# Thirteen tables looked up and thirteen gathered, with two pauses of GpSimd at the slot products

**Trace summary.** The page is one execution under the profiler, slowest core; times in us unless marked ns, Lnnn a source line. Parts: engine busy times, 40 slices in busy tenths (PEclk is TensorE's granted clock), DMA queues, the critical chain, the costliest instruction groups (busy, mean ns, idle before and its releaser), DMA issues.

```text
span 131.5 us, 3431 instructions
## 1 busy us (share of the span) xinstructions
PE 100.8 (77%) x1510; PEld 84.7 (64%) x1510; DVE 65.1 (50%) x111; ACT 53.9 (41%) x82; POOL 66.2 (50%) x66
## 2 busy tenths in 40 slices
PE   6999599999999999821112189962179999999994
PEld 6778377888888888511101178941067898899791
DVE  2699969899899978300000007330015454641511
ACT  4496999593976704000000003900102660571311
POOL 3878888888788878777777102778500000000000
PEclk9999999999999999995555558997557999999999
DMA  3899999996111112122122000212100000000000
GB/s 63 259 295 420 379 401 429 389 382 251 51 42 40 45 45 60 40 60 59 41 60 56 24 0 0 57 42 60 47 12 0 0 0 0 0 0 0 0 0 1
DMA packets 4093, 13.51 MB, mean 103 GB/s; under 512 B 1331, under 2 KB 1333, under 8 KB 3574
## 3 DMA queue, kind: packets, MB, share of 16 engines
q1 hardware_dynamic: 2162, 9.48, 19.6%
q0 software_dynamic: 1920, 3.94, 10.8%
q10 hardware_dynamic: 4, 0.00, 0.0%
HBM read 13.42 MB, written 0.00 MB: 102 GB/s over the span
## 4 chain that ended last, share of the span: by engine, by line
PE 76%; issue 21%; ACT 1%; DVE 0%
PE bank L373 16%; PE bank L410 13%; PE prod L404 12%; PE prod L373 11%; PE bank L520 6%; PE bank L382 5%; PE bank L323 4%; PE prod L429 3%; PE bank L327 3%; PE bank L443 2%; PE bank L436 1%; ACT pairs L733 1%; PE bank L417 0%; PE prod L417 0%; DVE h L634 0%
## 5 line engine op out<-in xcount | busy, mean ns | idle before, releaser
L315 POOL DMA_INDIRECT emb<-in_tbl,ids_sb x60 | 65.6, 1093 | 27.6 <-issue 17.7
L404 PE MATMUL prod<-xT 128*27 128x27 f32 x1024 | 16.2, 208 | 24.6 <-issue 24.6
L540 DVE TENSOR_SCALAR mask<-ids_h,ids_sb 128x1024 fp32r<-128x1024 int16 (+1 forms) x46 | 30.5, 701 | 4.0 <-issue 1.7
L404 PEld LDWEIGHTS prod<-xT 128*27 128x27 f32 x1024 | 13.5, 120 | 27.5 <-issue 27.0
L612 DVE STREAM_TRANSPOSE inter_s<-prod 128x288 f32<-128x288 f32 (+1 forms) x8 | 4.6, 612 | 31.1 <-PE prod L404 31.1
L373 PE MATMUL bank<-mask,high 128*128 128x512 f32 x46 | 15.2, 394 | 0.0
L373 PE MATMUL bank<-mask,low 128*128 128x512 f32 x46 | 15.0, 390 | 0.0
L730 ACT COPY pairs_s<-inter_s 128x117 f32<-128x117 f32 x8 | 2.3, 292 | 29.0 <-DVE inter_s L612 27.7
L410 PE MATMUL bank<-pairs,w_sb 117*128 117x128 f32 x96 | 11.8, 279 | 0.4
L410 PEld LDWEIGHTS bank<-pairs,w_sb 117*128 117x128 f32 x96 | 11.0, 192 | 1.1 <-ACT pairs L733 1.0
L549 DVE TENSOR_TENSOR low<-table,high 128x1024 fp32r<-128x1024 f32 (+1 forms) x9 | 11.7, 1305 | 0.1
(11 more groups left out here) (55 smaller groups left out, 108.8 us busy)
## 6 DMA issues: line engine op xcount, KB each, us to landing
table<-in_resident SPq DMA_DIRECT2D x2, 1024.0 KB, 12.3
w_sb<-in_weights SPq DMA_DIRECT2D x1, 1792.0 KB
table<-in_resident SPq DMA_DIRECT2D x1, 1280.0 KB
table<-in_resident SPq DMA_DIRECT2D x4, 256.0 KB
table<-in_resident SPq DMA_DIRECT2D x2, 512.0 KB
emb<-in_tbl,ids_sb POOLq DMA_INDIRECT x60
ids_h<-in_other_ids SPq DMA_DIRECT2D x1, 896.0 KB
table<-in_resident SPq DMA_DIRECT2D x1, 640.0 KB
```

What stands on the lines that cost most here:

```text
L315: nc.gpsimd.indirect_dma_start(out=rows(t, c), out_offset=None, in_=gathered[c], in_offset=bass.IndirectOffsetOnAxis(ap=ids_sb[:, i:i + 1] ...
L404: mm = nc.tensor.matmul(prod[SLOT_PITCH * q:SLOT_PITCH * q + SLOTS, i, 0:SLOTS], x, x, start=True, stop=True)
L540: nc.vector.tensor_scalar(made(step)[:, 0:n, :], ids_h[:, 2 * b:2 * b + n, :], col_sb[:, row:row + 1], None, ALU.is_equal).then_inc(s_mask, 1)
```

**Starting point.**

| what | value |
| --- | --- |
| time, median of 3 runs | 105.31 us (104.97 to 106.49) |
| profiled execution, from its first to its last instruction (span) | 131.5 us |
| TensorE busy | 100.8 us (77%) |
| VectorE, ScalarE, GpSimd busy | 65.1, 53.9, 66.2 us |
| chain that ended last | TensorE 76%, issue 21%, ScalarE 1% |
| 60 indirect gathers on GpSimd | 65.6 us, 1093 ns each |
| mean granted TensorE clock | 0.883 |

**Computes.**

```python
e = jnp.stack([tbl_0[ids[:, 0]], ..., tbl_25[ids[:, 25]]], axis=1)
combined = jnp.concatenate((dense_features[:, None, :], e), axis=1)    # 512 x 27 x 128
interactions = jnp.einsum('bfd,bgd->bfg', combined, combined)
z = jnp.concatenate((dense_features, interactions[:, iu, ju]), axis=1)  # upper triangle, 351
h = jnp.concatenate([z, r_dense_features], axis=1)                      # 512 x 607
h = jnp.maximum(h @ W_top1 + b_top1, 0.0)                               # 512 wide
h = jnp.maximum(h @ W_top2 + b_top2, 0.0)                               # 256 wide
y = h @ W_top3
```

**Modification.** Thirteen tables are resident instead of 11, so 13 instead of 15 are gathered, in groups of 4, 3, 3 and 3. The gathered rows have columns of their own for every tile, and the gathers no longer wait for transposes (`s_tr`). Instead GpSimd waits ahead of tile 3's second group until the slot products of tile 0 are done, and ahead of its third group until those of tile 1 are. To make room, the buffers of the later stages lie in the memory of the loaded tables. The order of ScalarE's copies ahead of the first tile is fitted to 13 tables.

```diff
-RESIDENT = 11
+RESIDENT = 13
 GATHERED = TABLES - RESIDENT
...
-GROUPS = [(0, 4), (4, 4), (8, 4), (12, 3)]
+GROUPS = [(0, 4), (4, 3), (7, 3), (10, 3)]
...
+PAUSES = {(3, 1): 1, (3, 2): 2}
...
-ON_ACT = [(5,), (2, 4), (0,), (0,), (0,), ()]
+ON_ACT = [(5,), (2, 4), (0,), (0,), (0,), (0,), ()]
...
-        emb = sb("emb", [P, 2 * GATHERED, D])
+        emb = sb("emb", [P, TILES * GATHERED, D])
...
+        after_tables = table[:].rearrange("p b n -> p (b n)")
+        sizes = (SLOTS * (ROW_PITCH + 1) + 1, K_TILES * K_PAIRS, K_TILES * P, HID1, HID2)
+        begins = [sum(sizes[:i]) for i in range(len(sizes) + 1)]
+        inter_s, pairs_s, pairs, h1, h2 = [after_tables[:, begins[i]:begins[i + 1]] for i in range(len(sizes))]
...
-        look_banks = [l1_bank, half_bank, l1_bank, half_bank, l1_bank, [y_bank]]
+        look_banks = [l1_bank, half_bank, l1_bank, half_bank, l1_bank, half_bank, [y_bank]]
...
-            return emb[:, t % 2 * GATHERED + c, :]
+            return emb[:, t * GATHERED + c, :]
...
             for t in range(TILES):
                 for g, (first, n) in enumerate(GROUPS):
-                    if t >= 2:
-
-                        pool.wait_ge(s_tr, NG * (t - 2) + g + 1)
+                    if (t, g) in PAUSES:
+
+                        pool.wait_ge(s_prod, PAUSES[t, g])
                     for c in range(first, first + n):
...
-            act.wait_ge(s_known, 8)
-            nc.scalar.copy(*pack_known(0, 0, 9))
-            keep(4)
             act.wait_ge(s_known, 10)
-            nc.scalar.copy(*pack_known(0, 9, 2)).then_inc(s_ready, 1)
+            nc.scalar.copy(*pack_known(0, 0, 11))
+            keep(5)
+            act.wait_ge(s_known, 12)
+            nc.scalar.copy(*pack_known(0, 11, 2)).then_inc(s_ready, 1)
```

More of the change, by code:

```diff
@@ L123, in build @@
         xT = sb("xT", [D, MATMULS, QUADS, SLOT_PITCH])
-        inter_s = sb("inter_s", [P, SLOTS * (ROW_PITCH + 1) + 1])
-        pairs_s = sb("pairs_s", [P, K_TILES, K_PAIRS])
-        pairs = sb("pairs", [P, K_TILES, P])
         w_sb = sb("w_sb", [P, W_END])
         w1_sum = sb("w1_sum", [P, HID1])
-        h1 = sb("h1", [P, HID1 // P, P])
-        h2 = sb("h2", [P, HID2 // P, P])
         table_load = sb("table_load", [1, 2])
+        after_tables = table[:].rearrange("p b n -> p (b n)")
+        sizes = (SLOTS * (ROW_PITCH + 1) + 1, K_TILES * K_PAIRS, K_TILES * P, HID1, HID2)
+        begins = [sum(sizes[:i]) for i in range(len(sizes) + 1)]
+        inter_s, pairs_s, pairs, h1, h2 = [after_tables[:, begins[i]:begins[i + 1]] for i in range(len(sizes))]
+        pairs_s = pairs_s.rearrange("s (k i) -> s k i", k=K_TILES)
+        pairs = pairs.rearrange("i (k s) -> i k s", k=K_TILES)
+        h1 = h1.rearrange("i (n s) -> i n s", s=P)
+        h2 = h2.rearrange("i (n s) -> i n s", s=P)
         y_row = sb("y_row", [1, BATCH])
@@ L164, in build @@
         s_w = sem("s_w")
-        s_gather = [[sem(f"s_gather{i}_{g}") for g in range(NG)] for i in range(2)]
+        s_gather = [[sem(f"s_gather{t}_{g}") for g in range(NG)] for t in range(TILES)]
         s_first = sem("s_first")
@@ L317, in _ @@
                             in_offset=bass.IndirectOffsetOnAxis(ap=ids_sb[:, i:i + 1], axis=0),
-                        ).then_inc(s_gather[t % 2][g], 16)
+                        ).then_inc(s_gather[t][g], 16)
         @block.tensor
@@ L395, in turn_later @@
                         pe.wait_ge(s_pack[g - T_BANKS], t + 1)
-                    pe.wait_ge(s_gather[t % 2][g], 16 * (t // 2 + 1) * GROUPS[g][1])
+                    pe.wait_ge(s_gather[t][g], 16 * GROUPS[g][1])
                     turn(t, g)
@@ L712, in _ @@
                 upper_parts(b + 2)
-                pack_first(b)
+                if b < NG:
+                    pack_first(b)
                 for k in ON_ACT[b + 2]:
```

**Outcome.** Run time went up by 4.2%.

The kernel after takes 109.66 us (median, 109.22 to 110.04), the kernel before 105.35 us: a ratio of 1.042, 95% interval 1.038 to 1.046, so 4.3 us slower.

What follows compares the result with a forecast made beforehand. TensorE was taken to bound the kernel where the change acts: 99.8 us without stalls plus 8.3 us of net work gives 108.1 us if all 5.5 us of stall come back, 113.6 if none; forecast 110.5 us, range 104.5 to 114.

Steps and rivals of the forecast that it cites:

- The cost of the look-ups: TensorE's path ahead of the first slot product: two more looked-up tables add 40 matmuls of 0.2273 us, 9.1 us.
- The net work on the path: Added look-ups less saved transposes on TensorE's path: grows by about 8.3 us.
- The stall that comes back: Slot products waiting while GpSimd gathers: the pauses end the overlap and return at most some 5.5 us.
- The bound of 5.5 us: Slot products: at most some 5.5 us of the unprofiled 105.31 us can be stall, against 99.8 us without stalls.
- a span of 99.8 us: Whole run without stalls: 54.87 us to the first product, three tiles of 10.93 us, 12.1 us for the last.
- What gives it back: Slot products beside GpSimd's gathers: the two pauses end that overlap and can remove the stall, at most some 5.5 us.
- The transposes: Two fewer per tile, about 0.1 us each, 0.9 us over four tiles, partly taken back by ScalarE's longer copy.
- The room of GpSimd: GpSimd: 52 gathers at 1.25 us end well ahead of the last tile's need, even with pauses.
- The way to a faster kernel: Look-ups faster without the profiler, some 10 us of real stall, ending at 103 us; chance 0.1 of over 2% faster.

**Why the prediction was right, and which step of it failed.**

The forecast was 110.5 us and slower; 109.66 us was measured. The main cause is the look-up of two more tables, ahead of the first slot product on TensorE, which begins 8.8 us later for it. About half comes back: 4.1 us because fewer gathers run beside the slot products, and 0.6 us from fewer transposes.

**The cost of the look-ups: right.** It was put at 40 matmuls of 0.2273 us, 9.1 us. In the chains the last look-up groups take 13.64 us for 60 matmuls before and 9.10 + 9.07 + 4.54 = 22.71 us for 100 after: 9.07 us more, at an unchanged 0.227 us each. With one transpose fewer in two groups, and some hundredths earlier, the first slot product moves from 54.79 to 63.57 us, by 8.8 us. With 11 looked-up and 15 gathered tables put back into the changed kernel (with their groups of gathers and order of copies), and all else of the change kept, it took 105.31 us against 109.66 us: the time of the kernel before, so the tables are the cause. The net work on the path, look-ups less transposes, was put at 8.3 us and came out at 8.2.

**The stall that comes back: right in its bound, wrong in its ground.** The prediction read 24.6 us of stalls of the slot products, held most of them for something that exists only under the profiler, and allowed at most 5.5 us to be real. Between that and none it took 3.1 us, a value near the middle that no row gave. The reason falls: a second profiled execution of the unchanged kernel had a span of 103.5 us and no such stall, so it was that one execution and not the profiler. What made it so is open; it did not come again. Nor did the stall stand only beside gathers, as the prediction read it: in the first tile it lasted until 76.09 us, 3.4 us beyond the end of the gather at 71.75 us. The real stretch in the second trace is 4.7 us: 4.08, 3.69 and 3.71 us for the first three tiles' products, beside which GpSimd gathers, against 2.27 us for the last, beside which it doesn't. The change leaves 2.88, 2.27, 2.27 and 2.27 us and so gives back 1.20 + 1.42 + 1.44 = 4.1 us, 1 us more than the forecast. The bound of 5.5 us was near by two errors that partly cancel: it compared a span of 99.8 us with a time, which is 1.8 us longer than its span, and it gave the first tile the length of a later one, 0.8 us too much, as that tile has fewer transposes and no result of a tile before. That the forecast came within 1 us is luck as far as this term goes.

**What gives it back: half of the mechanism.** The prediction named the pauses alone. Without them the changed kernel took 110.76 us, so they are worth 1.1 us. In its trace the first tile's products took 4.08 us instead of 2.88 and the second's 2.59 instead of 2.27, so that 1.5 of the 4.1 us go by the pauses. The other 2.5 us come from how few gathers are left when the products begin. By the timelines 24 of 60 had still to start at the first product before, and 10 of 52 after: 8 fewer exist, and GpSimd does 6 more while the look-ups run 8.8 us longer. So it is done before the third tile's products even with the pauses. That gathers which are no longer there give this back was shown on the kernel before: with its last 7 gathers left out (TensorE transposes older rows in their place), and gathers still beside the first two tiles, it took 103.83 us instead of 105.25, and the third tile's products fell from 3.71 to 2.27 us.

**The transposes: right in size, too careful.** Two fewer per tile were put at 0.9 us, part of which ScalarE's longer copies would take back. They took back nothing that shows: after the first product, the three later tiles are 0.6 us shorter beyond the products' own gain (8.8 - 4.1 - 0.6 gives the 4.1 us between the spans of 103.5 and 107.6 us).

**The room of GpSimd: right at 13 gathers, and it would have been wrong at 15.** After the change the last gather starts at 82.89 us, well ahead of the last tile's transposes at 93.10 us. The 1.25 us that the prediction gave each gather hold for the late ones only: the first 43 took 1.45 us each (2.84 to 65.17 us), which the wide margin covers. In the kernel before, one pause for the first tile alone cut its products from 4.08 to 2.37 us and still made the kernel slower, 109.80 us: the last gather started at 88.78 instead of 84.16 us, and its rows landed 2.47 us later, so that TensorE waited 3.2 us and then ran a stretch at a granted clock of 0.50 (1.2 GHz). From issue to landing that kernel's 60 gathers took at least 2.4 us:

```profile
DMA to landing us min/median/max: 2.4/2.6/7.7
```

The Trainium skill, "DMA: Bandwidth & Descriptors", section "Anatomy of one DMA — SWDGE (gpsimd) path", puts a fixed part of about 2.0 us on each DMA that GpSimd issues, whatever its size; the trace agrees as far as it goes: the gathers of 128 rows, all of one size, took 2.4 us at least and 2.6 us in the median, and no run parts a fixed share from the rest.

**The way to a faster kernel did not come about.** The prediction named one, to 103 us: look-ups that run faster outside that trace, and some 10 us of real stall. The look-ups run at 0.227 us in every trace, and the stretch was 4.7 us.

**What to carry to other kernels.**

Before a row of a trace enters a sum, hold the span of the traced execution against the measured times: here it was at least 26 us longer than every other, and what it showed as 24.6 us of stall was 4.7 us. A pause that keeps one engine from disturbing another is free only as far as the paused engine has room; room that is bought with 8.8 us on the busiest engine for a disturbance of 4.7 us in all can't pay, even if every bit comes back. Where a table can be gathered or looked up, compare the look-ups' time on TensorE's path (4.5 us for a table here) with what its four gathers disturb, not with the gathers' own 1.25 us each.

**What the runs showed of the hardware that was not expected.**

- Of the stages that the traces show both with and without gathers, only the slot products, the one with the most instructions per us, are stretched. A tile's slot products are 256 matmul and 256 weight-load records in 2.27 us and take 3.7 to 4.1 us when GpSimd gathers throughout. The 24 matmuls of layer 1 (0.12 us each) take 2.94 us at 61.66 us in the second trace of the kernel before, beside gathers, and again 2.94 us at 90.16 us in the kernel after, 6 us behind the end of its last gather. The look-ups follow each other every 0.227 us beside gathers, and in the kernel before with one pause also from 52.45 to 53.58 us, while GpSimd stands still.
- In the stretched products of the second trace the chain that ended last repeats a pattern: 30 of its matmuls in 0.68 us, a wait of 0.09 us, 13 in 0.40 us, a wait of 0.08 us, in all 1.25 us, which is the time from one gather's start to the next (79.17, 80.42, 81.66 us). So the slowing has the period of the gathers.
- One execution of the kernel before had a span of 131.5 us, with the same products drawn out to over 20 us in one tile. None of the later ones did this.
- The moving of the gathered rows alone does not stretch the products. Two windows of 0.18 us from the first tile's products in the kernel after (window, length, busy us and records of TensorE's matmuls, its weight loads, VectorE, ScalarE and GpSimd, clock, DMA share, GB/s), one while GpSimd works at its last gather ahead of the first pause and no data moves, one when GpSimd stands still and the rows of that gather arrive:

```profile
64.29:64.47 0.18, 0.16 (x16) 0.10 (x12) 0.00 (x0) 0.00 (x0) 0.18 (x1) 1.00 0.00 0
...
65.91:66.09 0.18, 0.18 (x44) 0.18 (x35) 0.00 (x0) 0.00 (x0) 0.00 (x0) 1.00 0.59 182
```

In the second window TensorE gets through 44 matmul records, as many as between the two, when neither GpSimd works nor data moves, and in the first through 16. So GpSimd's own work at a gather slows the products without any data moving, and data that move without it do not; through what the two engines meet, the runs do not show.
